# Weights' maxima, skip products and the second sequence's inputs at other places of a state-space loop

## The diff under test

The weights' maxima, scales and inverses (`weight_scales`) stand behind scan 0 instead of scan 5, and GpSimd's product with the inverses behind read 2 instead of read 10. The two skip products, both in item 3, come in items 5 and 18. Sequence 1's dt product, softplus, positive part, b and c products and their evictions, the high parts and the lower parts come one to five items later.

```diff
@@ GpSimd, behind read(i)
-                if i == 3:
-                    second_dt_u()
-                if i == 5:
-                    second_rest()
-                if i == 7:
-                    lowest(1)
-                if i == 10:
+                if i == 2:
                     pool.wait_ge(w_steps, 3)
                     nc.gpsimd.tensor_tensor(blocks(wn[:, :]), blocks(wq[:, :]), spread(wri[:, :]), ALU.mult).then_inc(w_pool, 1)
+                if i == 6:
+                    second_dt_u()
+                if i == 7:
+                    second_rest()
+                if i == 8:
+                    lowest(1)
@@ ScalarE, prep(g), behind decay(g)
-                if g == 3:
+                if g == 7:
                     softplus(1)
-                if g == 6:
+                if g == 9:
                     second_b_c()
-                if g == 8:
+                if g == 5:
                     act.wait_ge(a_prep, prepared['decay'])
...
@@ VectorE
             drive(0)
             scan(0)
+            weight_scales()
             drive(1)
             for i in range(1, NI):
...
-                if i == 3:
+                if i == 7:
                     positive(1)
-                if i == 5:
-                    weight_scales()
@@ TensorE
-            def skip():
+            def skip(s):
                 pe.wait_ge(a_prep, prepared['diag'])
                 pe.wait_ge(s_second, 16)
-                for s in range(NSEQ):
-                    mm(bank[Y_BANK[s]][:, 0:SEQ], diag[:, :], xt[:, s * SEQ:(s + 1) * SEQ], True, False,
-                       skip_group_check=True)
+                mm(bank[Y_BANK[s]][:, 0:SEQ], diag[:, :], xt[:, s * SEQ:(s + 1) * SEQ], True, False,
+                   skip_group_check=True)
@@ TensorE, prep(g), behind the spreads of item g
-                if g == 2:
+                if g == 6:
                     second_dt()
-                if g == 5:
+                if g == 8:
                     second_b_c()
@@ TensorE, the loop
                 spread_item(i)
-                if i == 3:
-                    skip()
+                if i == 5:
+                    skip(0)
+                if i == N0 + 2:
+                    skip(1)
                 prep(i)
```

## What the kernel has to compute

```python
dt = softplus(x @ dt_w.T + dt_b);  A = -exp(log_A)          # (16,256,128), (128,32)
b  = x @ B_w.T + B_b;              c = x @ C_w.T + C_b      # (16,256,32)
h  = exp(A * dt_t) * h + (dt_t * x_t) * b_t                 # for each t, state 128 x 32
y  = sum_n(h * c_t) + D_skip * x_t
x  = layernorm(x + y)
x  = layernorm(x + real(ifft(fft(x) @ w)) + bias)
x  = layernorm(x + rwkv_time_mix(x))
x  = layernorm(x + fp4_linear(silu(fp4_linear(x, w_gate)) * fp4_linear(x, w_up), w_down))
# fp4_linear quantises x and w in blocks of 16: scale = max|block| / 6
```

## Baseline

| | before |
|---|---|
| median of 3 runs (lowest, highest) | 118.42 us (118.22, 120.75) |
| profiled execution, its span | 118.24 us, 116.4 us |
| VectorE, TensorE, GpSimd, ScalarE busy | 86%, 73%, 66%, 54% of the span |
| one drive, one scan (mean) | 0.679, 1.209 us |
| VectorE's idle before drives (three times, all ended by TensorE) | 2.3 us |
| one read on GpSimd (mean) | 1.271 us |
| one reduce_batch (8 products) at 20.62 us | 0.64 us |
| spreads of DT and U for one item (4 products) at 20.09 us | 0.60 us |
| scale step and inverse behind the weights' maxima, from 23.79 us | end at 24.6 us |
| split_middle (2 steps) and brep, crep (2 steps) on ScalarE | 0.3 us from step to step |

### Profiler output for the unedited kernel

The page is one execution under the profiler, slowest core; times in us unless marked ns, Lnnn a source line. Parts: engine busy times, 40 slices in busy tenths (PEclk is TensorE's granted clock), DMA queues, the critical chain, the costliest instruction groups (busy, mean ns, idle before and its releaser), DMA issues.

```text
span 116.4 us, 1712 instructions; the slowest of 8 cores (116.1 to 116.4 us)
## 1 busy us (share of the span) xinstructions
PE 84.9 (73%) x527; PEld 52.1 (45%) x527; DVE 100.2 (86%) x165; ACT 62.8 (54%) x192; POOL 77.4 (66%) x104
## 2 busy tenths in 40 slices
PE   5998996825999664866468795774955797799470
PEld 4766884304564421422123253534833455356260
DVE  5389689999889999999999999984999789999800
ACT  4269572997088875484754406454285714314161
POOL 2505376967959986779977871899636704685941
PEclk9999999996569999999955899999997559999999
DMA  3982110011110000000000000000000000000011
GB/s 98 193 279 69 45 45 6 0 35 37 26 40 3 6 3 0 0 0 0 0 0 0 0 0 6 0 0 3 0 0 0 3 0 0 6 0 0 0 45 45
DMA packets 3081, 2.89 MB, mean 25 GB/s; under 512 B 512, under 2 KB 2688, under 8 KB 3072
## 3 DMA queue, kind: packets, MB, share of 16 engines
q1 hardware_dynamic: 3072, 2.78, 9.2%
HBM read 1.73 MB, written 0.26 MB: 17 GB/s over the span
## 4 chain that ended last, share of the span: by engine, by line
DVE 42%; issue 21%; PE 21%; ACT 8%; POOL 5%; POOLq 1%; DVEq 0%; ACTq 0%
PE bank L1025 20%; DVE bank L790 12%; DVE hh L798 7%; ACT av L470 3%; DVE hp L939 3%; DVE hn L941 3%; POOL rstd L351 2%; DVE ham L921 2%; POOL ve L349 2%; DVE hv L917 2%; DVE xn L898 1%; DVE xsc L894 1%; DVE rec L873 1%; DVE hri L926 1%; DVE hp L934 1%
## 5 line engine op out<-in xcount | busy, mean ns | idle before, releaser
L341 POOL TENSOR_TENSOR pp<-hh,crep 128x512 f32<-128x512 f32 x31 | 39.2, 1271 | 12.4 <-DVE hh L798 11.4
L798 DVE TENSOR_TENSOR_SCAN hh<-av,bank 128x512 f32<-128x512 f32 x32 | 38.6, 1209 | 0.0
L470 ACT ACTIVATE av<-bank,asc 128x255 f32<-128x255 f32 x64 | 26.9, 475 | 17.7 <-PE bank L1025 17.6
L1025 PE MATMUL bank<-du,sel 128*128 128x256 bf16 x104 | 19.7, 309 | 13.4 <-DVE hh L798 13.3
L790 DVE TENSOR_TENSOR bank<-bank,brep 128x512 f32<-128x512 f32 x32 | 21.7, 679 | 2.3 <-PE bank L1025 2.3
L1025 PEld LDWEIGHTS bank<-du,sel 128*128 128x128 bf16 x104 | 8.3, 105 | 26.6 <-DVE hh L798 18.9
L1025 PE MATMUL bank<-idle 128*128 128x512 bf16 (+1 forms) x47 | 11.9, 393 | 1.2 <-DVE idle L721 1.2
L1025 PE MATMUL bank<-pp,first 128*32 128x256 f32 x128 | 11.1, 429 | 1.3 <-DVE pp L807 1.3
L1025 PE MATMUL bank<-x2T,wmix 128*128 128x128 f32 (+1 forms) x36 | 6.4, 321 | 2.2 <-ACT x2T L588 2.2
L1025 PEld LDWEIGHTS bank<-idle 128*128 128x128 bf16 x47 | 5.4, 116 | 4.7 <-DVE idle L721 1.2
L1025 PEld LDWEIGHTS bank<-x2T,wmix 128*128 128x128 f32 x36 | 5.0, 190 | 3.6 <-ACT x2T L588 2.9
(11 more groups left out here) (165 smaller groups left out, 179.0 us busy)
## 6 DMA issues: line engine op xcount, KB each, us to landing
du<-part SPq DMA_DIRECT2D x24, 32.0 KB, 1.9
mat<-in_mats SPq DMA_DIRECT2D x1, 640.0 KB, 8.2
wq<-in_wq SPq DMA_DIRECT2D x1, 560.0 KB, 7.1
first<-in_first SPq DMA_DIRECT2D x1, 269.0 KB, 2.9
out_rows<-yo SPq DMA_DIRECT2D x4, 64.0 KB, 1.6
first<-in_first SPq DMA_DIRECT2D x1, 222.0 KB, 3.3
```

Of the source, the lines that this page charges most:

```text
L341: nc.gpsimd.tensor_tensor(seqs(pp[i % NH][:, :]), seqs(hh[i % NH][:, :]), slots(crep, i), ALU.mult).then_inc(read_g, 1)
L470: ins = nc.scalar.activation(a[:, k, 1:SEQ], dt[:, k, 1:SEQ], ACT.Exp, scale=asc[:, g:g + 1])
L798: nc.vector.tensor_tensor_scan(hh[i % NH][:, :], av[i % NB][:, :], bank[U_BANK[i % NU_BANK]][:, :], 0.0, ALU.mult, ALU.add).then_inc(state ...
L1025: return nc.tensor.matmul(o, lhsT, rhs, start=start, stop=stop, **kw)
```

## A guess before measuring

The prediction took VectorE to bound the loop, one drive and one scan, 1.71 us an item. Drive 11's net delay of 2.7 us, carried to the end, gave 118.42 + 2.7 = 121.1 us, range 119.4 to 122.4.

## On the chip

Change in run time: +3.9%.

| | before | after |
|---|---|---|
| median (lowest, highest), 4 runs each | 118.41 us (118.22, 120.75) | 122.75 us (122.72, 123.39) |
| profiled execution, its span | 118.24, 116.4 us | 122.77, 121.0 us |
| spans of the 8 cores | 116.1 to 116.4 us | 118.5 to 121.0 us |
| VectorE's idle before drives, slowest core | 2.3 us | 5.5 us (0.28 of it ahead of drive 0) |

Slower by 3.9%: ratio 1.0386, 95% interval 1.0343 to 1.0429. The page of after, its slowest core (1): span, busy time, the granted clock, and the groups of the drives and of sequence 1's b and c products.

A forecast was written before the change was run, and what follows sets the result against it.

The forecast's parts named there:

- The loop after drive 11 carries the loss to the end: VectorE's loop: drives from 12 on follow without a gap, so what drive 11 loses or gains is carried to the end.
- the stacked parts: Later in the loop: they were forecast to land some microseconds ahead of item 16.
- The early part gains 2 us: Behind scan 0: 2.1 us of scales cover idle of 0.96 and 0.36 us; drive 7 at about 22.5, not 24.53 us.
- VectorE stalls ahead of drive 9: Positive(1) one item ahead of TensorE's b and c products: stall of about 2.4 us, drive 9 at 28.8 us, 0.9 late.
- The Fourier products wait for c: Item 10 on TensorE: c, evicted behind split_middle and GpSimd's work, comes at about 31.5 us; products start then, not at 28.48.
- The clock "may add a little": TensorE's granted clock, already 0.5 to 0.6 around 26 to 35 us, may add a little; no size given.
- Drive 11 is 2.7 us late: After Fourier products of 1.9 us, a reduction and spreads, drive 11 comes at about 35.1 instead of 32.41 us.
- The rival named: GpSimd and ScalarE make c early enough to hide behind the first stall; only 0.9 us stays, 119.3 us; within 2%: 0.38.

## Afterwards

### Why the direction was right and the time too low

The main cause, shown: sequence 1's dt, u, b and c made one to four items later, in items 6 to 9. With them put back, and the early maxima and the split skip products kept, the kernel took 117.69 us instead of 122.75, 1.2% less than before the change, and VectorE had no idle in the loop; with the maxima alone put back it stayed slow, at 123.89 us. The new places make two waits in one chain: VectorE idles 3.8 to 4.2 us ahead of drive 9 and 0.65 to 2.1 us ahead of drive 11.

- **The loop after drive 11 carries the loss to the end: right.** On a core at the usual clock (120.6 us for 116.3) drive 11, scan 31 and the end are all 4.3 us later, and no core idles ahead of a drive after 11, so the stacked parts came in time. What the forecast leaves out is the part behind the loop: on the slowest core of that execution (121.0 us for 116.4, its clock at 0.81 there) it grew by 1.2 us.
- **The early part gains 2 us: right.** Drive 7 was forecast at 22.5 us and came at 22.4 to 22.5 on the cores whose first scan starts at the same time as before. The 2.1 us of scales cover the idle of 0.96 us: with them put back it returned, and drive 7 came at 23.5 us. The 0.36 us did not return, so moving TensorE's products out of items 2 and 3 is enough to remove that one.
- **VectorE stalls ahead of drive 9, as its positive part stands only one item ahead of the products that need it: right in mechanism, mis-sized.** The forecast was 2.4 us (b and c products 1.1, reduction 0.64, spreads 0.6); it measured 3.8 to 4.2, and 4.21 on the core read here. The step that failed is the price of these three: they were priced at full clock, although the forecast itself had TensorE waiting right ahead of them. After 3.49 us idle the granted clock was 0.50, and they took 2.04, 1.08 and about 1.0 us. With TensorE kept busy in that wait by 14 products on an idle operand, VectorE's idle was 2.40 us on all eight cores, the forecast's own sum. The trace of the kernel before shows the same fall on its slowest core: TensorE idles 2.49 us and, after 0.61 us of products, 1.10 us more, the granted clock is 0.50 from 28 to 34 us, and the Fourier products at 28.48 take 1.91 us, where they take 1.13 at full clock.

```profile
26.37 0.61 PE L1025 MATMUL bank<-du,sel 128*128 128x256 bf16 x4 [2.49 <-DVE hh L798]
```

The Trainium skill, page "TensorE: Matmul & The Clock Gate", section "What's actually happening", has a gate that passes half or all of the clock's pulses by how busy the array has lately been; the trace of the core read here agrees, with 1.00 before the idle, 0.50 behind it, and products 1.86 times as long (2.04 over 1.10 us). On the slowest core of that execution it was 0.81 before and 0.50 behind.
- **The Fourier products wait for c: right, about 0.9 us later than forecast.** They were forecast at 31.5 us and start at 32.36 on the core above. The chain went another way at first: not through GpSimd's dt, u and remainders, but through the slowed spreads of item 9 and decay 9, behind which ScalarE's middle parts and c stand. The way forecast is only a little shorter: with the first wait filled as above, c was bound by the remainders and the products started at 31.57 us. Evicting b and c one item earlier removed the wait on every core and gave 2.4 us (120.33 for 122.75 us; 1.4% over the kernel before in place of 3.9%).
- **The clock "may add a little": wrong, and with the stall above it is the step that failed.** It added 1.4 to 1.8 us ahead of drive 9, which the filled wait shows, and it made the cores unequal, which is read from the traces and not tested by itself: no run kept the clock up in item 10 alone. On six cores item 10's Fourier products took 1.1 to 1.3 us, the reduction behind them 0.64 to 0.73, and the idle ahead of drive 11 was 0.65 to 1.1 us; on two cores with the clock still or again at half they took 1.5 and 2.05 us and 1.08, and the idle was 2.1. Drive 11 is later by 2.2 to 4.3 us, core against core. The metric is the slowest core: before the change all spans lay within 0.3 us, after it within 2.5.
- **Drive 11 is 2.7 us late: close for most cores, partly by luck.** The median of the eight is 3.0 us. But two errors stand against each other: the Fourier products began 0.7 to 1.0 us later than forecast on the four cores whose first scan starts as before, and on three of these four they took 1.1 us where the forecast had 1.9, the length at half clock.
- **The rival named, c hidden behind the first stall and 119.3 us:** did not come. Even with c early the kernel took 120.33 us, as the first stall was 4.2 us and not 2.4. With c early and the first stall filled down to 2.4 us, drive 11 was not 0.9 us late, as the rival's sum has it, but where it was before the change (31.8 to 32.4 us): the idle of 0.97 us that the kernel before had ahead of it was gone as well. The time was still 120.52 us.

What stays open is the part behind the loop. From the start of scan 31 to the end cores took 48.3 to 49.3 us with the clock at full, 49.8 to 50.1 us where it stood near 0.8 or lower for most of that time, and 50.8 to 50.9 us where it fell to half over the last products: two cores with sequence 1 put back, two with the first wait filled, one with the filled wait and c early. That last kernel had drive 11 where it had been before the change and yet took 120.52 us; on its slowest core six of the last down products took 1.49 us, on the fastest 0.83.

### What to carry to other kernels

When a piece of work moves in a software pipeline, count how many items lie between a producer on one engine and its consumer on another. Here the b and c products stood two items behind the positive part and cost VectorE nothing; one item behind it, VectorE waited 4.2 us. The distance alone does not settle it: with two items restored at the new place VectorE still waited 0.67 to 2.48 us, and TensorE waited 1.78 us for the positive part where it had waited 1.07. A wait also has to be priced with what it does to TensorE's clock, and on many cores with the slowest core's clock, not the usual one's. And of two waits in a chain the second can take back what the first gives: shortening the first alone, by up to 1.8 us, gave 0.1 us (122.63 for 122.75; 3.3% and 3.9% over the kernel before, the intervals overlap), removing the second alone 2.4 us.

### What the runs showed of the hardware

The granted clock fell to 0.50 in an idle time of TensorE of 3.49 us or just behind it; with that wait filled it fell after a later one of 2.53 us, and with the positive part one item earlier, on one core, in one of 1.78 us with 0.39 us of products and another 1.10 us of idle ahead of it. The same waits do not do it on every core: in that last kernel all eight cores waited 1.78 us, and the products behind took 1.10 us on four of them, 1.14 to 1.43 on three and 2.04 on one. Nor does the clock come back at the same time: on two cores of the changed kernel's profiled execution, where the b and c products took 2.04 us on both, it was back near 29.5 us on one and at about 35.6 us on the other, and their drives 11 are 1.6 us apart (0.3 us at drive 9). A further idle of 1.70 us lay in between on the first and of 1.07 us on the second, so that idle alone does not explain it. Why the cores differ was not tested.

The end of the kernel is as uneven. With sequence 1 put back, two cores showed a clock of 0.57 over the last products (108 to 112 us, core 4) where another had 1.00, and their spans were about 1.6 us longer. A gain of 1.7 to 2.9 us in the loop so came down to 1.1 us in the time (118.78 to 117.69); in the one execution of four without such a core the time was 116.46 us.
